# First-pass sums copied out by ScalarE and VectorE in turns and added by an accumulating transfer, in a two-pass graph attention kernel

**Profiler page.** How to read it: one execution, slowest core, us unless ns; L and a number is a source line. 1 busy time by engine, 2 the same in 40 slices (tenths; PEclk the granted TensorE clock), 3 DMA queues, 4 the chain that set the end, 5 groups by cost and what they waited for, 6 DMA issues and landing times.

```text
span 231.4 us, 7366 instructions; the slowest of 8 cores (229.7 to 231.5 us)
## 1 busy us (share of the span) xinstructions
PE 211.0 (91%) x3301; PEld 202.7 (88%) x3301; DVE 210.7 (91%) x307; ACT 195.5 (84%) x220; POOL 29.0 (13%) x56
## 2 busy tenths in 40 slices
PE   6998899699999999999997999799899999999920
PEld 5687749599999999999997999799899999999920
DVE  1399889999999999898989999999999999997793
ACT  2279957799999999999995999999999999991340
POOL 2033919500000000000000031000000000000111
PEclk9999999999999999999999999999999999999985
DMA  6999999999999999999982018020202112000002
GB/s 146 285 298 108 81 89 84 74 80 86 85 86 87 86 90 84 87 85 90 85 123 54 17 36 108 0 50 8 43 3 50 20 33 45 4 3 3 0 25 68
DMA packets 9952, 16.72 MB, mean 72 GB/s; under 512 B 832, under 2 KB 4160, under 8 KB 9536
## 3 DMA queue, kind: packets, MB, share of 16 engines
q0 software_dynamic: 6656, 10.81, 51.0%
q1 hardware_dynamic: 3120, 5.31, 8.2%
q10 hardware_dynamic: 144, 0.13, 0.2%
HBM read 38.47 MB, written 0.52 MB: 169 GB/s over the span
## 4 chain that ended last, share of the span: by engine, by line
DVE 50%; PE 27%; issue 14%; ACT 4%; DMA 2%; another core or an unknown queue 1%; POOLq 0%; POOL 0%; DVEq 0%
DVE mask L543 17%; DVE mask L532 17%; PE ps L369 14%; PE ps L365 7%; DVE vals L648 4%; DVE fbuf L659 4%; PE ps L312 3%; PE ps L292 2%; ACT mask L403 2%; ACT hp L419 2%; DMA w_att<-in_weights 2%; DVE hp L680 1%; DVE hp L753 1%; DVE fbuf L625 0%
## 5 line engine op out<-in xcount | busy, mean ns | idle before, releaser
L369 PE MATMUL ps<-vals,mask 128*128 128x132 f16 x2048 | 180.1, 219 | 0.0
L403 ACT ACTIVATE mask<-d_bc,s_all 128x1024 fp8e4<-128x1024 f32 x158 | 166.6, 1156 | 0.0
L369 PEld LDWEIGHTS ps<-vals,mask 128*128 128x128 fp8e4 x2048 | 159.0, 96 | 0.0
L365 PE MATMUL ps<-vals,adj_low 128*128 128x132 f16 x512 | 90.0, 221 | 4.3 <-DVE mask L543 4.2
L365 PE MATMUL ps<-vals,x_all 128*128 128x132 f16 x512 | 89.7, 221 | 1.5 <-DVE mask L543 1.4
L532 DVE TENSOR_SCALAR mask<-d_bc,neg_s 128x1024 fp8e4<-128x1024 f32 x98 | 70.5, 748 | 0.7 <-ACT hp L419 0.7
L365 PEld LDWEIGHTS ps<-vals,adj_low 128*128 128x128 fp8e4 x512 | 49.2, 96 | 5.2 <-DVE mask L543 2.9
L365 PEld LDWEIGHTS ps<-vals,x_all 128*128 128x128 fp8e4 x512 | 49.2, 96 | 1.8 <-DVE mask L543 1.8
L543 DVE SCALAR_TENSOR_TENSOR mask<-mask,x_all 128x1024 int32<-128x1024 int32 x32 | 39.0, 1223 | 2.7 <-DMA x_all<-in_adj 2.7
L543 DVE SCALAR_TENSOR_TENSOR mask<-mask,adj_low 128x1024 int32<-128x1024 int32 x32 | 38.9, 1217 | 0.0
L877 POOL DMA_DIRECT2D vals<-fbuf x7 | 3.7, 534 | 145.6 <-DVE fbuf L659 145.6
(11 more groups left out here) (88 smaller groups left out, 72.8 us busy)
## 6 DMA issues: line engine op xcount, KB each, us to landing
adj_low<-in_adj POOLq DMA_DIRECT2D x16, 256.0 KB, 25.4
x_all<-in_adj POOLq DMA_DIRECT2D x16, 256.0 KB, 62.3
x_all<-in_xT SPq DMA_DIRECT2D x3, 1024.0 KB, 13.5
vals<-fbuf POOLq DMA_DIRECT2D x7, 264.0 KB, 2.9
x_all<-in_xT SPq DMA_DIRECT2D x2, 256.0 KB, 4.3
x_all<-in_xT SPq DMA_DIRECT2D x1, 512.0 KB, 7.6
x_res<-in_x_own SPq DMA_DIRECT2D x1, 512.0 KB, 6.5
x_res<-bias_bc POOLq DMA_DIRECT2D x1, 512.0 KB, 6.5
```

The costliest lines, as they stand in the source:

```text
L365: nc.tensor.matmul(ps[:, b, HP * 2 * PW:SETS * 2 * PW].rearrange("p (l h v) -> p l h v", l=2, h=HP), adj_unit(u)[:, j, m], v.rearrange("p ...
L369: last = nc.tensor.matmul(ps[:, b, h * 2 * PW:(h + 1) * 2 * PW].rearrange("p (l w) -> p l w", l=2), mask8[:, k % NMASK, h, j, m], v[:, :, ...
L403: return nc.scalar.activation(mask8[:, k % NMASK, h, j, :], d_bc[:, i * HP + h, :], ACT.Sign, bias=s_all[:, at:at + 1], saturate=False)
```

**Old kernel.**

| what | before |
|---|---|
| median of 3 runs | 233.47 us (233.41 to 233.67) |
| time of the profiled execution, its span on the slowest core | 233.22 us, 231.4 us |
| busy PE, DVE, ACT (share of the span) | 211.0 us (91%), 210.7 us (91%), 195.5 us (84%) |
| comparisons, line 532 | x98, mean 748 ns |
| signs, line 403 | x158, mean 1156 ns |
| copies of the sums, line 456, on ACT | x8, 3.2 us |
| bias transfer into x_res, 512 KB | 6.5 us from issue to landing |

**Computes.**

```python
def gnn(x, adj_matrix, weight, att_src, att_dst, bias):     # x 8192x128, adj 8192x8192 of 0 and 1
    h_prime = (x @ weight.T).reshape(n, 4, 32)
    alpha_src = jnp.sum(h_prime * att_src, axis=-1)
    alpha_dst = jnp.sum(h_prime * att_dst, axis=-1)
    C = alpha_src[None, :, :] + alpha_dst[:, None, :]
    adj_t = adj_matrix.T[..., None]
    tau = adj_t * jnp.exp(jnp.maximum(0.2 * C, C))
    att_weights = tau / jnp.sum(tau, axis=1, keepdims=True)
    z = jnp.einsum('mnh,nhf->mhf', adj_t * att_weights, h_prime)
    return z.reshape(n, 128) + bias
out = layernorm(x + gnn(x, adj, weight, att_src, att_dst, bias), axis=-1)
```

**Patch.** The first pass's sums have the high parts of a bank together, then the low parts. ScalarE copies out the even banks, after the signs of unit 34 in place of unit 33, and VectorE the odd ones, after packing unit 32. A DMA that accumulates adds the low half to the high half; another adds x_res to y. The steps of the end of pass one stand behind other units. From unit 30 on VectorE compares three units ahead in place of two. Early on, the two signs of unit 4 are made among ScalarE's start-up work, one target copy goes from VectorE to ScalarE, unit 6 has one comparison and three signs in place of two and two, and unit 1 is packed ahead of the scaling of the exponentials. What is cut from the diff below only renames views in the last steps of pass two.

```diff
--- before.py
+++ after.py
@@ -73,16 +73,22 @@
     EARLY_SIGNS = ((2, 0), (3, 0), (5, 1), (6, 1), (7, 2), (8, 2), (9, 3), (11, 3))
     PACKS_AT = [11]
     EARLY_UNITS = 4
+
     LEAD = 2
+    LEAD_GROWS = (30,)
     ADJ_FIRST = 3
     X_BEFORE_ADJ = 3
     RES_BEHIND = 29
     ADJ_HALF = UNITS // 2
     WEIGHTS_AT = 10
-    BIAS_BEHIND = 11
-    SUMS_AT = 1
-    FIRST_ENDS = 8
-    ENDS_AT = 4
+    ADDS_BEHIND = 10
+
+
+    SUMS_AT = 2
+    VECTOR_SUMS_AT = 0
+
+    FIRST_ENDS = [5, 6, 7, 8, 9, 13]
+    RES_ADD_BEHIND = 12
     WARM = 28
     WA_WARM = 8
     KEEP_WARM = 12
@@ -91,7 +97,7 @@
 
     def vector_pairs(k):
         if k < UNITS:
-            return PAIRS[:1] if k >= EARLY_UNITS and k % 2 else PAIRS[:2]
+            return PAIRS[:1] if k >= EARLY_UNITS and k % 2 or k in (6,) else PAIRS[:2]
         if k < UNITS + 5 or k >= TOTAL - 3:
             return PAIRS[:2]
         return PAIRS[:1] if k < UNITS + 14 or k % 2 else PAIRS[:2]
@@ -124,7 +130,9 @@
         hq = hp[:, :, :].rearrange("p s (q v) -> p (s q) v", v=VW)
 
 
-        raw = hp[:, 0, 0:BLKS * SETS * 2 * PW].rearrange("p (b k c) -> p b k c", b=BLKS, k=SETS)
+
+
+        raw = hp[:, 0, 0:BLKS * SETS * 2 * PW].rearrange("p (b l c) -> p b l c", b=BLKS, l=2)
 
         fbuf = sb("fbuf", [P, NF, WIDE * HP, 2, VW], F32)
         vals = sb("vals", [P, NV, 2, WIDE, HALF], F16)
@@ -218,10 +226,13 @@
         masks_ready = sem("masks_ready")
         units_done = sem("units_done")
         sums_done = sem("sums_done")
-        sums_out = sem("sums_out")
+        sums_out_scalar = sem("sums_out_scalar")
+        sums_out_vector = sem("sums_out_vector")
         low_out = sem("low_out")
         first_end = sem("first_end")
         res_biased = sem("res_biased")
+        parts_added = sem("parts_added")
+        res_added = sem("res_added")
         zeros_ready = sem("zeros_ready")
 
         final_step = sem("final_step")
@@ -236,13 +247,19 @@
         LAST = slice((PASSES - 1) * HP * FO, FEAT)
 
         def block_sums(b):
-            return ps[:, b, 0:SETS * 2 * PW].rearrange("p (k c) -> p k c", k=SETS)
+            return ps[:, b, 0:SETS * 2 * PW].rearrange("p (k l c) -> p l k c", k=SETS, l=2)
+
+        def parts(b):
+            return raw[:, b, :, :].rearrange("p l (k c) -> p l k c", k=SETS)
 
         def totals(own):
-            return raw[:, own, HP, 0:RW].rearrange("p b (h v) -> p b h v", h=HP)
+            return raw[:, own, 0, 2 * RW:3 * RW]
 
         def masked(own, k):
-            return raw[:, own, 0:HP, k * VW:(k + 1) * VW]
+            return raw[:, own, 0, 0:HP * PW].rearrange("p b (h n v) -> p b h n v", h=HP, n=2)[:, :, :, k, :]
+
+        def by_head(sums):
+            return sums.rearrange("p b (h v) -> p b h v", h=HP)
 
         def weights_of(own, i):
             return (w_m[:, i * HP:(i + 1) * HP, own].rearrange("p h b -> p b h").unsqueeze(3)
@@ -334,11 +351,11 @@
 
             def open_block(i, b):
                 if i:
-                    pe.wait_ge(sums_out, b + 1)
+                    pe.wait_ge((sums_out_scalar, sums_out_vector)[b % 2], b // 2 + 1)
                 elif b == 2:
-                    pe.wait_ge(dbc_vector, 3)
+                    pe.wait_ge(dbc_scalar, 5)
                 elif b == 3:
-                    pe.wait_ge(dbc_scalar, 5)
+                    pe.wait_ge(dbc_scalar, 6)
                 elif b == 4:
                     pe.wait_ge(h_copied, CHUNKS)
                 elif b == 6:
@@ -408,8 +425,19 @@
                 act.wait_ge(dbc_ready, i + 1)
                 nc.scalar.copy(d_bc[:, h, half * PIECE:(half + 1) * PIECE], ps[:, bank, :]).then_inc(dbc_scalar, 1)
 
+            turn = [0] * TOTAL
+
+            def early_sign(k):
+                j, h = scalar_pairs(k)[turn[k]]
+                turn[k] += 1
+                act.wait_ge(s_copied, k * UT // CH // S_CHUNKS + 1)
+                act.wait_ge(dbc_vector, h + 1)
+                act.wait_ge(dbc_scalar, h + 1)
+                last = sign(k, j, h)
+                if turn[k] == len(scalar_pairs(k)):
+                    last.then_inc(signs_ready, 1)
+
             copy_target(0, 2)
-            turn = [0] * TOTAL
             for c in range(CHUNKS):
                 act.wait_ge(h_ready, c + 1)
                 b0 = HBANKS[c % len(HBANKS)]
@@ -422,20 +450,15 @@
                     copy_target(2 * DBC_AFTER.index(c), 2 - 2 * DBC_AFTER.index(c))
                 for at, k in EARLY_SIGNS:
                     if at == c:
-                        j, h = scalar_pairs(k)[turn[k]]
-                        turn[k] += 1
-                        act.wait_ge(s_copied, k * UT // CH // S_CHUNKS + 1)
-                        act.wait_ge(dbc_vector, h + 1)
-                        act.wait_ge(dbc_scalar, h + 1)
-                        last = sign(k, j, h)
-                        if turn[k] == len(scalar_pairs(k)):
-                            last.then_inc(signs_ready, 1)
+                        early_sign(k)
             copy_target(4, 6)
-            copy_target(5, 7)
+            early_sign(EARLY_UNITS)
 
             act.wait_ge(shifted, 1)
             nc.scalar.activation(e12[:, 0:QC, 0], s_shift[:, 0:QC], ACT.Exp).then_inc(exps_ready, 1)
             nc.scalar.activation(e12[:, 0:QC, 1], s_shift[:, 0:QC], ACT.Exp, scale=0.2).then_inc(exps_ready, 1)
+
+            copy_target(5, 7)
 
             def high_parts(n):
                 if n >= NV:
@@ -453,28 +476,30 @@
 
             def evacuate(b):
                 act.wait_ge(sums_done, b + 1)
-                nc.scalar.copy(raw[:, b, :, :], block_sums(b)).then_inc(sums_out, 1)
+                nc.scalar.copy(parts(b), block_sums(b)).then_inc(sums_out_scalar, 1)
 
             for u in range(FIRST // UT):
                 act.wait_ge(first_f, u + 1)
                 nc.scalar.copy(vals[:, 0, 0, u * UT:(u + 1) * UT, :], factors(0, u * UT, (u + 1) * UT)).then_inc(first_hi, 1)
+            copy_target(6, 2)
             copy_target(7, 3)
             act.wait_ge(shifted, 2)
             nc.scalar.activation(e12[:, QC:SC, 0], s_shift[:, QC:SC], ACT.Exp).then_inc(exps_ready, 1)
             nc.scalar.activation(e12[:, QC:SC, 1], s_shift[:, QC:SC], ACT.Exp, scale=0.2).then_inc(exps_ready, 1)
+            early_sign(EARLY_UNITS)
             high_parts(1)
-            for k in range(EARLY_UNITS, TOTAL):
+            for k in range(EARLY_UNITS + 1, TOTAL):
                 if k == UNITS:
-                    act.wait_ge(dbc_vector, 3)
+                    act.wait_ge(dbc_scalar, 6)
                 signs(k)
                 for n in range(2, CAST_FROM):
-                    if k == max(PART_UNIT[n] - 3, EARLY_UNITS + n - 2):
+                    if k == max(PART_UNIT[n] - 3, EARLY_UNITS + n - 1):
                         high_parts(n)
                 if k == WEIGHTS_AT + 1:
                     act.wait_ge(weights_shifted, 1)
                     nc.scalar.activation(w_m[:, :, :], w_m[:, :, :], ACT.Exp, scale=0.8).then_inc(weights_ready, 1)
                 if k == UNITS + SUMS_AT:
-                    for b in range(BLKS):
+                    for b in range(0, BLKS, 2):
                         evacuate(b)
 
 
@@ -485,11 +510,11 @@
                     nc.scalar.activation(y[:, o, :], y[:, o, :], ACT.Identity, bias=nmean[:, o:o + 1],
                                          scale=rstd[:, o:o + 1]).then_inc(y_scaled, 1)
 
-            act.wait_ge(first_end, FIRST_ENDS)
+            act.wait_ge(first_end, len(FIRST_ENDS))
             for b0, nb in GROUPS:
                 for b in range(b0, b0 + nb):
                     act.wait_ge(sums_done, BLKS + b + 1)
-                    nc.scalar.copy(raw[:, b, :, PW:2 * PW], block_sums(b)[:, :, PW:2 * PW]).then_inc(low_out, 1)
+                    nc.scalar.copy(parts(b)[:, 1, :, :], block_sums(b)[:, 1, :, :]).then_inc(low_out, 1)
             for e in range(SCALAR_NORMS):
                 scale_group(e)
 
@@ -636,8 +661,6 @@
             shift(mxa[:, 0:HEADS], CH, TILES, slice(0, 1))
             shift(mxa[:, 0:HEADS], 0, TILES, slice(1, PASSES)).then_inc(shifted, 1)
             first_low_parts(1)
-            dve.wait_ge(dbc_ready, 7)
-            nc.vector.tensor_copy(d_bc[:, 3, 0:PIECE], ps[:, 2, :]).then_inc(dbc_vector, 1)
 
             def low_parts(n):
                 if n < CAST_FROM:
@@ -659,14 +682,16 @@
                 nc.vector.tensor_tensor(fbuf[:, n % NF, 0:shape[1], :, :], hq[:, q, :].unsqueeze(2).to_broadcast(shape),
                                         e12[:, q, :].unsqueeze(3).to_broadcast(shape), ALU.mult).then_inc(f_ready, 1)
 
+            def compared_to(k):
+                return k + 1 + LEAD + sum(k >= grows for grows in LEAD_GROWS)
+
             def compare_unit(k):
                 if k < EARLY_UNITS or k >= TOTAL:
                     return
                 if k >= NMASK:
                     dve.wait_ge(units_done, k - NMASK + 1)
                 if k == UNITS:
-                    dve.wait_ge(dbc_scalar, 5)
```

(71 more changed lines are left out.)

**Predicted.** The prediction took in-order VectorE to bound the kernel around the end of pass one, its work from the load at 117.65 to about 170 us setting the end. It summed -0.3 + 1.3 = +1.0 us to 234.5 us, range 232.6 to 236.3.

**Effect.** Slower: a run takes 0.53% more time than it did.

The changed kernel takes 1.0053 of the time before (95% interval 1.0031 to 1.0076), which is 1.2 us more: from 233.5 to about 234.7 us. The execution that was profiled took 234.41 us with a span of 232.6 us on its slowest core, where the one before took 233.22 us with a span of 231.4 us. (The ratio rests on the undisturbed executions, three of the changed kernel and six of the one before; in the others a whole die ran at a lower clock.)

What follows compares the result with a forecast made beforehand.

Steps and rivals of the forecast that it cites:

- the extra comparisons: On VectorE from unit 30 on, one more unit's two comparisons, 1.41 us less overlap, were to add 1.33 us.
- ahead of every later packing: From unit 30 on, the 1.33 us would delay each packing, given back only at the end of pass two.
- the net of the copies and the dropped additions: VectorE behind the load at 117.65: loses additions of 1.81 and 0.68 us, gains four copies, 2.2; net about -0.3 us.
- the early edits: Unit 4's signs, one target copy and unit 1's packing act before the load at 117.65, so 0 us.
- the accumulating transfers: Sums' transfer, 1.6 times the bias transfer's bytes; both ahead of unit 40's cast, may make VectorE wait some tenths.
- The sum of +1.0 us: Whole kernel: -0.3 us from copies and dropped additions plus 1.3 us from the longer lead.

**Why the kernel became slower, and why the prediction was right.**

**The main cause: the longer lead, taken on where VectorE has no idle time.** VectorE runs its instructions in order, and TensorE starts a unit only when VectorE has packed its flags. With the lead raised at unit 30, the two comparisons of one more unit stand ahead of the packings of units 30 and 31; on the slowest core the last wait for an adjacency load is already past there. The packing of unit 31 starts at 126.14 us in place of 125.01 on the slowest core, and from its start to the end of the core both kernels need the same 106.4 to 106.5 us. With the lead alone put into the kernel before, it took 1.0078 of the time (1.0051 to 1.0104); with the lead alone taken out of the changed kernel, 1.0004 (0.9992 to 1.0015), against 1.0053 (1.0031 to 1.0076) for the whole change. With the same lead taken on at unit 22, where VectorE still waits for loads, the changed kernel took 0.9993 (0.9979 to 1.0007). So the place costs, not the length. The Trainium skill, "PSUM — Partial Sum Buffer", section "Engine vs sequencer instructions", states that VectorE's queue is strictly first in, first out; the trace agrees: the packing of unit 30 starts at 121.34, behind four comparisons that end then, though two of these are for unit 33.

Point by point:

- *The prediction put the extra comparisons at 1.33 us, on the path.* Right on the slowest core: unit 31 came 1.13 us later, from a load wait that ended 0.10 earlier, so the stretch between grew by 1.23 us. On the five cores where VectorE had also waited for the load of unit 30, it grew by 0.6 to 1.1 only.
- *It put this cost ahead of every later packing, given back only at the end.* Right in what it does to the time, as TensorE is busy 43.00 of 43 us from 175 to 218 in both kernels and nothing is won back there. Not right for every packing: where the unit compared ahead has one comparison in place of two, half of the cost is not there. The lag is 0.83 us at unit 47, where TensorE waits (0.54 us), and 0.17 at unit 48, where it does not.
- *It put the net of the copies and the dropped additions on VectorE at -0.3 us, as time of the kernel.* This step missed. VectorE's own sum is near it: the four copies put 1.92 us into its timeline, the two dropped additions took 1.72 and 0.60 out of it, and of the 1.13 us at unit 31 there are 0.83 left at unit 47. But of this nothing reached the time: from the packing of unit 31 to the end both kernels need 106.4 to 106.5 us. The copies stand right behind unit 32 and the dropped additions stood behind units 36 and 42, so the packings in between come later, and TensorE waits for some of them. With everything but the longer lead the kernel took 1.0004 (0.9992 to 1.0015); there TensorE waited 1.86 us between 132 and 148 where it had waited 1.92 between 148 and 170, and needed 106.8 us from the packing of unit 31 on.
- *It counted 0 for the early edits, since pass one meets again at the load.* Right: alone they gave 0.9993 (0.9983 to 1.0003). What it did not see is the granted clock: TensorE's first wait near 42 us grew from 1.30 to 2.06 us, and on six of the eight cores the clock was 0.72 to 0.79 on average from 43 to 49. On the slowest core the wait at unit 31 absorbed the delay: it grew by 0.36 us only, where the packing came 1.13 later.
- *It feared that the accumulating transfers, ahead of the cast for unit 40, would make VectorE wait some tenths.* That did not happen: the sums landed after 8.7 us, the bias after 11.0 (6.5 before), and the profile has no wait of VectorE for either.
- *The sum of +1.0 us* stands against 1.2 us measured (0.0053 of 233.5). Without the -0.3 it would have been 1.3, as near, so the time alone doesn't decide on that term; the traces do.

The price of a copy out of PSUM is worth noting. One of 396 columns took 559 ns on VectorE and one of 512 columns 691, which is 1.14 ns for each further column. A comparison of 1024 columns from SBUF took 744 ns, 0.73 ns a column with its fixed part. The Trainium skill, "VectorE: DVE Perf Modes", section "Why PSUM operands drop a tier", states that an fp32 operation with a PSUM operand has only the base rate, as PSUM gives VectorE one read port. The two rates of this trace agree with it, though a copy and a comparison are different instructions and no run here copies the same columns from SBUF.

**What to carry to other kernels.**

Where an in-order engine feeds the bottleneck, working further ahead is free only if the extra work is taken on in front of a wait that the engine has anyway; taken on behind the last such wait, it delays the next hand-over by its full length, here 1.23 us on the slowest core, and the end with it if the bottleneck never gets enough work in store. Ask for each moved piece of work which hand-over comes next behind it. And an engine that loses work in one place and gains as much in another a few units earlier moves the bottleneck's waits without removing them: sum the waits over the whole stretch before counting a saving. Where cores wait for loads at different times, compare the stretch from one hand-over to the end on all of them: it was the same to 0.1 us here while the spans of the cores differed by up to 2.

**What the runs showed of the hardware.**

A single wait of TensorE of 2.06 us amid dense work was followed, on six of the eight cores of the changed kernel's profiled execution, by a granted clock below full speed. On the slowest core TensorE was busy 2.94 of the 5 us from 38 to 43, and from 43 to 49 it issued 79 matmuls at a mean granted clock of 0.72, with 0.50 (1.2 of 2.4 GHz) from 45 to 47; the wait was ended by VectorE's packing. On two other cores of the same execution the same wait stood, and the clock stayed at 1.00; one of them was busy the same 2.94 us from 38 to 43. These two then waited another 1.1 us for the next packing, which the six slowed ones did not: one issued 85 matmuls from 43 to 49 with that wait, the slowest core 79 without it. In the kernel before, two shorter waits (1.3 and 1.1 us) stood there on every core, and the clock stayed at 1.00 from 43 to 49. Here a later wait of TensorE absorbed the loss; no run here shows what it costs where none follows.
